# When the first five weight pieces of the experts are rounded: at the end of attention, or beside norm and routing

### What is the reference?

```python
x = x + attention(layernorm(x))                 # 32 heads of 8, 8 key/value heads
h = layernorm(x)
logits = h @ Wr.T                               # 8 experts
topk_w, topk_idx = top_k(logits, 2)             # combine = softmax of the two, else 0
x = x + swiglu(h, Wg_s, Wu_s, Wd_s) + sum(combine[:, e] * swiglu(h, Wg[e], Wu[e], Wd[e]) for e in range(8))
# swiglu(x, wg, wu, wd) = (silu(x @ wg) * (x @ wu)) @ wd, 256 -> 128 -> 256
x = x + delta_rule(layernorm(x))
x = x + lut_ffn(layernorm(x))
```

### Which lines change?

The five pieces move ahead in the programs of ACT and POOL. ACT rounds them behind its last copy of the attention probabilities and ahead of its copies of the transposed heads; it waits there for the expert weights in the first sequence. POOL subtracts them ahead of the norm's reciprocal root; so that their buffers are free (the `lo` pieces lie over the transposed probabilities), it waits for the value matmuls of the last but one, then of the last key/value head. The pieces, their buffers and the loop over the experts are as they were.

```diff
+class ExpertWeights:        # up_part, down_part, up_rest, down_rest: as before, now shared by both layers
...
 def attention_layer(...):   # ScalarE, behind the last copy of probsT
+        if arrived:
+            act.wait_ge(*arrived["experts"])
+        parts.up_part(act, 0)
+        parts.up_part(act, 1)
+        parts.down_part(act, 0)
+        parts.up_part(act, 2)
+        parts.down_part(act, 1)
         for k in range(KD):
             act.wait_ge(headsT_mm, k + 1)
             act.activation(headsT[:, k, :], head_bank[k][:, 0:SEQ], ACT.Copy).then_inc(headsT_ready, 1)
...
 def experts_layer(...):     # GpSimd
+        pool.wait_ge(values_mm, NKV - 1)
+        parts.up_rest(pool, 0)
+        parts.up_rest(pool, 1)
+        pool.wait_ge(values_mm, NKV)
+        parts.down_rest(pool, 0)
+        parts.up_rest(pool, 2)
+        parts.down_rest(pool, 1)
         norm_rstd(pool, C, w, var_ready, rstd_ready)
-        up_rest(0)
-        up_rest(1)
-        down_rest(0)
-        up_rest(2)
-        down_rest(1)
...
                             # ScalarE
-        up_part(0)
-        up_part(1)
-        down_part(0)
         norm_copy(act, w, banks[0], xnT_psum, xnT_ready)
-        up_part(2)
-        down_part(1)
         act.wait_ge(shift_ready, 1)
         act.activation(weight, shifted, ACT.Exp).then_inc(exp_ready, 1)
```

More of the change, by code:

```diff
@@ L507, in rests, with __init__, up_part, down_part @@
                               ALU.subtract).then_inc(self.q_rest, 1)
-def attention_layer(block, sem, C, ar, banks, x, arrived=None):
+class ExpertWeights:
+    def __init__(self, C, sem):
+        self.order = [NE] + list(range(NE))
+        self.up_source = lambda n: C["gate_up"][:, :, self.order[n], :, :]
+        self.down_source = lambda n: C["down"][:, self.order[n], :]
+        self.rounded = Arena(C["rounded_work"], WORK)
+        self.rounded.at = ATTENTION_AT
+        self.up_hi = [self.rounded.take(KD, 2, INTER) for _ in range(RING)]
+        self.down_hi = [self.rounded.take(D) for _ in range(RING)]
+        self.rounded.at = ROPED_AT + NT * NROPE
+        self.up_lo = [self.rounded.take(KD, 2, INTER) for _ in range(RING)]
+        self.down_lo = [self.rounded.take(D) for _ in range(RING)]
+        self.up_hi_ready, self.up_lo_ready = sem("up_hi_ready"), sem("up_lo_ready")
+        self.down_hi_ready, self.down_lo_ready = sem("down_hi_ready"), sem("down_lo_ready")
+        self.up_mm, self.down_mm = sem("up_mm"), sem("down_mm")
+    def up_part(self, act, n):
+        if n < NE + 1:
+            if n >= RING:
+                act.wait_ge(self.up_mm, n - RING + 1)
+                act.wait_ge(self.up_lo_ready, n - RING + 1)
+            act.activation(self.up_hi[n % RING], self.up_source(n), ACT.Copy).then_inc(self.up_hi_ready, 1)
+    def down_part(self, act, n):
+        if n < NE + 1:
+            if n >= RING:
+                act.wait_ge(self.down_mm, n - RING + 1)
+                act.wait_ge(self.down_lo_ready, n - RING + 1)
+            act.activation(self.down_hi[n % RING], self.down_source(n), ACT.Copy).then_inc(self.down_hi_ready, 1)
+    def up_rest(self, pool, n):
+        if n < NE + 1:
+            pool.wait_ge(self.up_hi_ready, n + 1)
+            if n >= RING:
+                pool.wait_ge(self.up_mm, n - RING + 1)
+            pool.tensor_tensor(self.up_lo[n % RING], self.up_source(n), self.up_hi[n % RING].bitcast(F32),
+                               ALU.subtract).then_inc(self.up_lo_ready, 1)
+    def down_rest(self, pool, n):
+        if n < NE + 1:
+            pool.wait_ge(self.down_hi_ready, n + 1)
+            if n >= RING:
+                pool.wait_ge(self.down_mm, n - RING + 1)
+            pool.tensor_tensor(self.down_lo[n % RING], self.down_source(n), self.down_hi[n % RING].bitcast(F32),
+                               ALU.subtract).then_inc(self.down_lo_ready, 1)
@@ L517, in attention_layer @@
+def attention_layer(block, sem, C, ar, banks, x, parts, arrived=None):
     split = Split(ar, None)
@@ L824, in _, with experts_layer @@
         dve.wait_ge(x_done, NT)
-def experts_layer(block, sem, C, ar, banks, x, arrived=None):
+    return pv_mm
+def experts_layer(block, sem, C, ar, banks, x, parts, values_mm, arrived=None):
     ar.at = 0
@@ L844, in experts_layer @@
     assert rounded.at <= ATTENTION_AT
[L845 to L852, removed]
+    up_hi, up_lo, down_hi, down_lo = parts.up_hi, parts.up_lo, parts.down_hi, parts.down_lo
+    rounded.at = parts.rounded.at + NT * D + KD * SEQ
     h_hi, h_lo = ([rounded.take(SEQ) for _ in range(3)] for _ in range(2))
     comb = C["comb"]
-    order = [NE] + list(range(NE))
+    order = parts.order
     n_exp = len(order)
@@ L860, in experts_layer @@
     router_mm, route, exp_ready, comb_ready = sem("router_mm"), sem("route"), sem("exp_ready"), sem("comb_ready")
-    up_mm, gate_ready, hT_ready, down_mm, x_added = sem("up_mm"), sem("gate_ready"), sem("hT_ready"), sem("down_mm"), sem("x_added")
+    up_mm, down_mm, up_lo_ready, down_lo_ready = parts.up_mm, parts.down_mm, parts.up_lo_ready, parts.down_lo_ready
+    gate_ready, hT_ready, x_added = sem("gate_ready"), sem("hT_ready"), sem("x_added")
     shift_ready, x_hi_ready, x_lo_ready = sem("shift_ready"), sem("x_hi_ready"), sem("x_lo_ready")
-    up_hi_ready, up_lo_ready, down_hi_ready, down_lo_ready = (
-        sem("up_hi_ready"), sem("up_lo_ready"), sem("down_hi_ready"), sem("down_lo_ready"))
     h_hi_ready, h_lo_ready = sem("h_hi_ready"), sem("h_lo_ready")
     up_bank = [banks[2], banks[3], banks[6]]
-    up_weights = lambda n: C["gate_up"][:, :, order[n], :, :]
-    down_weights = lambda n: C["down"][:, order[n], :]
     @block.gpsimd
     def _(pool):
[L872 to L887, removed]
-        norm_rstd(pool, C, w, var_ready, rstd_ready)
-        up_rest(0)
-        up_rest(1)
-        down_rest(0)
-        up_rest(2)
-        down_rest(1)
+        pool.wait_ge(values_mm, NKV - 1)
[5 more added lines that the diff above has]
+        parts.down_rest(pool, 1)
+        norm_rstd(pool, C, w, var_ready, rstd_ready)
         for n in range(n_exp):
-            up_rest(n + 3)
-            down_rest(n + 2)
+            parts.up_rest(pool, n + 3)
+            parts.down_rest(pool, n + 2)
     @block.tensor
@@ L982, in _ @@
             act.activation(gate, up_bank[n % 3][:, 0:SEQ], ACT.Silu).then_inc(gate_ready, 1)
-            up_part(n + 3)
-            down_part(n + 2)
+            parts.up_part(act, n + 3)
+            parts.down_part(act, n + 2)
             act.wait_ge(hT_ready, n + 1)
@@ L2259, in build @@
                 with nc.Block() as block:
-                    attention_layer(block, lambda name: sem("attn_" + name), C, ar, banks, x, arrived)
-                    experts_layer(block, lambda name: sem("moe_" + name), C, ar, banks, x, arrived)
+                    parts = ExpertWeights(C, lambda name: sem("moe_" + name))
+                    values_mm = attention_layer(block, lambda name: sem("attn_" + name), C, ar, banks, x, parts, arrived)
+                    experts_layer(block, lambda name: sem("moe_" + name), C, ar, banks, x, parts, values_mm, arrived)
                     delta_layer(block, sem, C, ar, banks, x, dram, x_prev, prev_out, next_in, arrived)
```

### What did one profiled run look like?

How to read it: one execution, slowest core, us unless ns; L and a number is a source line. 1 busy time by engine, 2 the same in 40 slices (tenths; PEclk the granted TensorE clock), 3 DMA queues, 4 the chain that set the end, 5 groups by cost and what they waited for, 6 DMA issues and landing times. The chain is left out here.

```text
span 567.1 us, 11179 instructions; the slowest of 8 cores (556.3 to 567.1 us)
## 1 busy us (share of the span) xinstructions
PE 481.5 (85%) x3856; PEld 350.1 (62%) x3856; DVE 419.6 (74%) x1198; ACT 318.5 (56%) x953; POOL 117.0 (21%) x127
## 2 busy tenths in 40 slices
PE   3867897798777899998987977987799999998897
PEld 1546575695552556686766755954685567777665
DVE  3975895786679878888786957956799588896521
ACT  0422893484762458786557943638632578685521
POOL 3000100670210013432400006812100032234100
PEclk9888899999887799999998999989889999999999
DMA  7872888000010300000000000000100200000000
GB/s 170 201 175 67 246 253 291 2 1 1 7 47 0 75 1 1 2 20 2 2 1 1 2 2 0 1 2 5 47 0 38 57 2 2 2 1 3 1 0 18
DMA packets 29895, 24.77 MB, mean 44 GB/s; under 512 B 17616, under 2 KB 28048, under 8 KB 29072
## 3 DMA queue, kind: packets, MB, share of 16 engines
q1 hardware_dynamic: 27216, 21.98, 14.4%
q10 hardware_dynamic: 2624, 2.08, 1.4%
HBM read 20.53 MB, written 2.82 MB: 41 GB/s over the span
## 5 line engine op out<-in xcount | busy, mean ns | idle before, releaser
L1293 POOL TENSOR_TENSOR work<-work,neg_half 128x4 f32<-128x4 f32 x16 | 16.5, 1031 | 112.0 <-DVE work L2049 112.0
L1398 PE MATMUL bank<-g_w,work 128*128 128x512 f32 x56 | 31.4, 700 | 9.3 <-DVE work L1959 5.8
L1959 DVE TENSOR_TENSOR work<-work 128x110 f32<-128x110 f32 (+20 forms) x236 | 38.5, 238 | 0.1
L348 PE MATMUL bank<-ident 128*128 128x512 bf16 x151 | 36.9, 380 | 0.0
L1807 DVE SCALAR_TENSOR_TENSOR work<-bank,conv_w,work 128x253 f32<-128x253 f32 (+2 forms) x72 | 29.3, 472 | 6.0 <-ACT work L1624 6.0
L268 PE MATMUL bank<-lut_one_hot,lut_diag 128*32 128x344 bf16 (+1 forms) x648 | 26.2, 322 | 8.6 <-DVE lut_one_hot L293 6.5
L1807 DVE SCALAR_TENSOR_TENSOR work<-psum_scores,conv_w,work 128x253 f32<-128x253 f32 (+2 forms) x72 | 29.1, 473 | 3.4 <-ACT work L1624 3.3
L1524 PE MATMUL bank<-o_w,work 128*128 128x256 f32 x128 | 30.5, 381 | 0.8 <-ACT work L1747 0.8
L1262 POOL TENSOR_TENSOR work<-work 128x512 f32<-128x512 f32 x16 | 21.5, 1342 | 45.3 <-ACT work L1667 45.3
L365 POOL TENSOR_TENSOR work<-work,neg_half 128x2 f32<-128x2 f32 x8 | 5.7, 715 | 116.2 <-DVE work L359 116.2
L268 PEld LDWEIGHTS bank<-lut_one_hot,lut_diag 128*32 128x32 bf16 x648 | 20.2, 105 | 15.3 <-issue 10.8
(11 more groups left out here) (284 smaller groups left out, 1307.0 us busy)
## 6 DMA issues: line engine op xcount, KB each, us to landing
qkv_w<-in_qkv_wT SPq DMA_DIRECT2D x1, 3072.0 KB, 22.4
gate_up<-in_gate_up SPq DMA_DIRECT2D x1, 2304.0 KB, 12.2
lut_index_bf<-scratch_index SPq DMA_DIRECT2D x12, 172.0 KB, 5.0
g_w<-in_g_wT SPq DMA_DIRECT2D x1, 2048.0 KB, 25.4
o_w<-in_o_wT SPq DMA_DIRECT2D x1, 2048.0 KB, 13.5
lut_index_bf<-scratch_index SPq DMA_DIRECT2D x12, 128.0 KB, 3.9
down<-in_down SPq DMA_DIRECT2D x1, 1152.0 KB, 16.6
work<-scratch_kk SPq DMA_DIRECT2D x8, 128.0 KB, 2.7
```

The costliest lines, as they stand in the source:

```text
L348: pe.matmul(bank, ones_and_zeros[:, 0:P], spread(ones_and_zeros, 1, 2), start=True, stop=True)
L1293: pool.tensor_tensor(rms, rms_b, C["neg_half"][:, 0:DREP], ALU.pow).then_inc(rms_ready, 1)
L1398: mm = pe.matmul(gate_bank[n], w["xnT"][:, k, chunk(c)], C["g_w"][:, k, g * 512:(g + 1) * 512], start=(k == 0), stop=(k == KD - 1))
L1959: dve.tensor_tensor(out, a, b, op).then_inc(inv_part[part], 1)
```

### What were the times without the change?

| | us |
|---|---|
| median of 3 runs | 565.33 |
| lowest to highest | 563.34 to 566.97 |
| the profiled execution, its time | 568.81 |
| its span on the slowest core (core 3) | 567.1 |
| spans of all cores | 556.3 to 567.1 |
| PE busy | 481.5 (85%) |
| DVE busy | 419.6 (74%) |
| ACT busy | 318.5 (56%) |
| POOL busy | 117.0 (21%) |

### Faster or slower?

Faster: a run takes 1.3% less time than it did.

The median fell from 565.14 us (4 runs, 563.34 to 566.97) to 557.5 us (4 runs, 555.14 to 560.17): ratio 0.987, 95% interval 0.9839 to 0.9901, or 5.6 to 9.1 us less. Some executions run at a lower granted clock on one of the two dies and take longer, whatever the kernel; all ratios here leave them out.

What follows compares the result with a forecast made beforehand. Between attention and the first expert a chain through DVE, not PE, was taken as the bound. Gains of 1.6 or about 2.6 us per sequence gave 3.2 to 5.2 us; 4.2 was taken, hence 561.1 us, range 559.0 to 563.9.

Steps and rivals of the forecast that it cites:

- the sum for the first down matmul: Experts, each sequence: first down matmul starts 1.6 us earlier if the last routing product still collides, about 2.6 us if not.
- The end of attention has room on ScalarE and GpSimd: End of attention: roundings (about 2.7 us) and subtractions (some 6 us) fit idle time; DVE reads PSUM and doesn't stretch.
- The norm products lose 2.0 us: Experts' norm, each sequence: two DVE products, 2.88 us beside POOL's subtractions, shrink by 2.0 us.
- the hold: Behind the norm: fillers keep PE until 343.98, so the second transpose comes only about 1.2 us earlier.
- The two small operations of the routing: Routing: the first 128x16 subtraction (0.79 us) and one more lose 0.6 and 0.4 us.
- Whether the last routing product still collides: Routing's end: product of 1.09 us may still meet POOL's next subtraction, a matter of 0.1 us; without collision 0.9 us gained.
- Without a collision 2.6 us for each sequence: First down matmul: about 2.6 us earlier, from PE's 1.66 us idle time and 1.0 to 1.2 us earlier start.
- Behind it TensorE sets 2.15 us per expert: Expert loop behind the first down matmul: PE sets a steady 2.15 us per expert, so the gain is kept.
- The strongest way to the other side: End of attention: subtractions stretch value copies and normalisation by what they free later; time 566.5 us, no chance of its own.

### Why the prediction had the side right and the size wrong

The main cause of the gain: before, VectorE operations with two SBUF operands waited for GpSimd's weight subtractions (weight minus rounded weight, 128x512 or 128x256), in the norm, and in the routing that decides when the first down matmul can start; the change puts the subtractions where VectorE's operations read PSUM. That took 3.7 and 3.3 us from the expert layers of the two sequences, 7.0 us of the 7.6 between the medians (565.14 to 557.5 us; the interval of the ratio allows 5.6 to 9.1). It is shown from both sides: five further subtractions with no reader, put beside norm and routing of the changed kernel, bring the time back to that of before (ratio 0.999), and narrowing the five to 16 columns in the unchanged order, with TensorE reading the rounded piece in place of the rest, gives 6.6 of the 7.0 us and the same ratio (0.987). With only the two subtractions beside the norm products added to the changed kernel, 3.9 of the 7.0 us were lost again; the other 3.1 belong to the routing. Rounding early on ScalarE doesn't bring the gain by itself: with the subtractions back in their old place the kernel took 1.0027 of before (the expert stretches 32.4 us each). The collisions then move from the routing to the split of the activations, which was worth about 1 us in the first sequence on the two cores whose TensorE kept its clock; but TensorE waited 1.04 us for that split, and on the other cores, and on all in the second sequence, it was granted a lower clock in the first up matmuls.

The Trainium skill, "SBUF — State Buffer", section "Who interferes with whom", has the rule: VectorE and GpSimd share a port pair under an exclusive lock, a VectorE instruction with two SBUF inputs contends with a GpSimd instruction that reads SBUF, and one with at most one SBUF input, outside the two-port modes, does not. The traces agree: 1.09 us for a 128x16 product of two SBUF operands behind a subtraction that had started 0.23 us earlier, 0.18 us for it without one, and 0.29 us for a product with one PSUM operand, with or without a subtraction beside it. A 128x512 cast with one SBUF input waited as well (0.94 us against 0.43 alone); in which mode it ran no row shows.

The step of the prediction that failed is the sum for the first down matmul: it was to start 2.6 us earlier at best, and for the forecast halfway between that and 1.6 us; it started 3.35 us earlier in the second sequence and 3.3 in the first. Point by point:

- The end of attention has room on ScalarE and GpSimd, and VectorE's work there doesn't stretch: right. ScalarE's idle time before the heads went from 4.66 to 2.50 us, GpSimd was done 4.2 us ahead of the next root, and the end of attention kept its 9.9 us.
- The norm products lose 2.0 us, but TensorE's fillers hold the second transpose, so that only 1.2 us arrive: the 2.0 us are right (2.88 to 0.88), the hold was mis-sized, and 1.75 us arrived. The prediction took the end of the filler group (343.98) for the time at which TensorE is free; about 1.2 us come out if the first transposes (some 0.4 us) and the filler between (0.38 us) are added behind it. The modelled ends of matmul groups overlap the starts of the next: in the trace after, the 17 fillers are shown until 336.45, and the first transposes start at 336.29; the second pair starts 0.43 us behind the first, filler included.
- The two small operations of the routing lose 0.6 and 0.4 us: right, 0.79 to 0.18 us and 0.71 to 0.29 us.
- Whether the last routing product still collides with GpSimd's next subtraction is a matter of 0.1 us, and the forecast took the middle of the two outcomes. It didn't collide, on any of the 8 cores, in either sequence, by a margin of 0.19 us on the slowest core. Halving cost 0.5 us for each sequence. The race came out the same way 16 times out of 16, which fits that both sides of it start from the split of the activations.
- Without a collision 2.6 us for each sequence, made of TensorE's 1.66 us of idle time and 1.0 to 1.2 us of its earlier start: this is the term that missed most. The first down matmul came 3.35 us earlier, 1.75 us of it the earlier start of the up matmuls and 1.6 us the idle time. The two parts as stated add up to 2.7 to 2.9 us, so the sum itself was 0.1 to 0.3 us short.
- Behind it TensorE sets 2.15 us per expert, so the gain is kept: right for the second sequence (3.35 us at the first down matmul, 3.3 us at the end). In the first it grew from 3.3 to 3.7 us, which no term had: the second down matmul was 0.3 us later than in the second sequence before (14.86 against 14.53 us behind the root) and hardly later after (11.22 against 11.16). ScalarE scales a piece of `o_w` (0.71 us) in between there, in the first sequence alone; that this is the reason is read from the order of the rows and was not tried.

So 4.2 us became 7.0: 1.0 by the race, 1.5 by the earlier start of PE, 0.3 to 0.4 by the first sequence. The remaining 0.6 us between 7.0 and the medians lies within the interval. The profiled execution after also had a higher clock than the one before, but the kernel with the five subtractions narrowed had the ratio 0.987 with a mean granted clock of 0.966 to 0.973 in the executions counted, against 0.964 to 0.974 for the kernel before on the same chip, so a gain of this size doesn't need a higher clock. Whether the change moves the clock as well is left open.

The strongest way to the other side, that the chain at the end of attention stretches by what is freed later, didn't happen: what VectorE does there reads PSUM, and its normalisation took 0.29 us with and without a subtraction beside it.

### What carries over to other kernels?

For each operation of GpSimd ask which VectorE operations with two SBUF operands lie beside it (the cast of one SBUF operand waited too), and put it beside those that read PSUM; a 128x16 operation can cost nearly as much as the 128x512 one that it meets (1.09 us beside 1.28). Moving only its producer earlier can bring nothing (1.0027 of before here): GpSimd then runs without pauses and meets other operations, which TensorE waits for. When sizing what a shorter operation lets through, take the distance between starts of matmul groups from another place of the trace, not the modelled end of the group ahead. Where two engines race, forecast each outcome with its chance, and don't average them.

### What did the runs show of the hardware?

- A delayed VectorE operation ended less than its own duration behind the GpSimd one, by about 0.14 us in each of these rows: the 128x16 product (0.18 us alone) started 0.23 us behind a subtraction of 1.28 us and ended 0.04 us behind its end; with the roundings early alone the 128x512 cast (0.43 us alone) ended 0.29 us behind a subtraction, the 128x512 subtraction of VectorE (0.69 us alone) 0.55 us behind one. The cast has one SBUF input and still waited. GpSimd pays as well where VectorE was first: 1.79 us for a subtraction that started 0.04 us behind VectorE's 128x512 subtraction of 0.69 us, where one alone took 1.27 us.
- With the roundings early alone, TensorE waited 1.04 us ahead of the first up matmuls (its weight load 1.13 us), right behind the router's, and on 14 of 16 occasions (8 cores, 2 sequences) was then granted less than the full clock in these matmuls: 0.72 as the mean of 6 us on the slowest core, 24 matmuls in 4.49 instead of 3.05 us. In the kernels before and after, where its weight load waited 0.22 us at that place, the clock stayed at 1.00 on every core. So 0.9 us more of waiting went with up to 1.4 us more of matmul time. That the wait is the cause is not shown: it wasn't varied alone, and in the kernel before TensorE waited 1.66 us ahead of the first down matmuls, right behind 36 up matmuls, and kept 1.00 for the next 6 us on every core in both sequences.
